# The fifth attention's core, regrouped: score blocks of one batch, 16 to a step, weighted sums one step later in TensorE's order

## The edit

The core of the fifth attention takes 8 steps instead of 32. A score block is now 64 by 64, of one batch alone, and two query heads lie above each other in the 128 partitions; a step takes half the heads of one tile, so that its 16 blocks of 128 by 64 make 1,024 columns in two PSUM banks. The two key heads of a pair lie in the upper and the lower 64 rows of the array and alternate. VectorE works on 1,024 columns at once: it adds the bias, takes the maxima, subtracts them and later sums the exponentials. ScalarE makes one exponential over the 1,024 columns, without bias and sum. GpSimd multiplies 1,024 columns, TensorE transposes 8 blocks of 128 by 128, and ScalarE copies the transposed blocks and the heads' outputs. The weighted sums are 8 matmuls of 64 keys by 256 columns in a step, in four quadrants of the array. TensorE's order is scores of step i+2, transposes of step i, weighted sums of step i-1. Queries are stored by batch in a layout `QT5[.., 8, batch, 128]`, and the bias table shrinks from 4,096 to 1,024 columns. The sixth attention keeps its functions; only its names and counts are adapted.

```diff
+        QT5 = area(0, 8, B, 2 * SEQ)
+        OT5 = area(0, 8, TT, 2 * P)
+        QT6 = OT6 = area(0, 16, TOK)
+        ALIBI = area(20480, 2, 8, SEQ)
-        PB5 = XNT[:, :, :]
-        PT5 = XN[:, 0:2, :]
+        PB5 = [area(21504 + 1024 * n, 1024) for n in range(3)]
+        PT5 = [XN[:, 2 * n:2 * n + 2, :].rearrange("p a n -> p (a n)") for n in range(2)]
...
+            # GpSimd
+            def core5(p):
+                for i in range(NSTEP[p]):
+                    pool.wait_ge(S("core_rl"), SOFT[p] + i + 1)
+                    v = PBS[p][i % 3].rearrange("p (u n) -> p u n", u=16)
+                    pool.tensor_tensor(v, v, LSUM[i % 2].unsqueeze(2).to_broadcast([P, 16, SEQ]),
+                                       ALU.mult).then_inc(S("core_pn"), 1)
...
+            # ScalarE
+            def core5(p):
+                def exps(i):
+                    act.wait_ge(S("unit_summed"), CORE[p] + i + 1)
+                    A(PBS[p][i % 3], PBS[p][i % 3], ACT.Exp).then_inc(S("unit_activated"), 1)
+                def turned(i):
+                    act.wait_ge(S("unit_used"), CORE[p] + i + 1)
+                    if i >= 2:
+                        act.wait_ge(S("core_pv"), SOFT[p] + NV[p] * (i - 1))
+                    A(PTS[p][i % 2], PSF[:, 2048:3072], ACT.Copy).then_inc(S("unit_evacuated"), 1)
+                def heads(i):
+                    for v in range(NV[p]):
+                        lo = head_banks(p, v)
+                        act.wait_ge(S("core_pv"), SOFT[p] + NV[p] * i + v + 1)
+                        for h in (0, 1):
+                            ins = A(head_rows(p, i, v)[:, :, h], PS[:, lo:lo + 2, :].rearrange("p b (k h q) -> p k h b q", k=4, h=2)[:, :, h],
+                                    ACT.Copy)
+                        ins.then_inc(S("core_oT"), 1)
+                for i in range(n):
+                    exps(i)
+                    if p == "d_" and i >= 2:
+                        heads(i - 2)
+                    if i >= 1:
+                        turned(i - 1)
...
+            # VectorE
+            def core5(p):
+                def totals(i):
+                    dve.wait_ge(S("unit_activated"), CORE[p] + i + 1)
+                    if i >= 2:
+                        dve.wait_ge(S("core_pn"), SOFT[p] + i - 1)
+                    link(V.tensor_reduce(LSUM[i % 2], PBS[p][i % 3].rearrange("p (u n) -> p u n", u=16), AX.X, ALU.add))
+                    V.reciprocal(LSUM[i % 2], LSUM[i % 2]).then_inc(S("core_rl"), 1)
+                for i in range(NSTEP[p]):
+                    lo = 1024 * (i % 2)
+                    pb = PBS[p][i % 3]
+                    dve.wait_ge(S("unit_projected"), CORE[p] + i + 1)
+                    if i >= 3:
+                        dve.wait_ge(S("unit_used"), CORE[p] + i - 2)
+                    if p == "d_":
+                        ins = V.tensor_tensor(pb.rearrange("p (u b n) -> p u b n", u=8, b=2),
+                                              PSF[:, lo:lo + 1024].rearrange("p (u b n) -> p u b n", u=8, b=2),
+                                              ALIBI[:, i % 2].unsqueeze(2).to_broadcast([P, 8, 2, SEQ]), ALU.add)
...
+                    ins.then_inc(S("unit_ready"), 1)
+                    if i >= 1:
+                        totals(i - 1)
+                    v = pb.rearrange("p (u n) -> p u n", u=16)
+                    dve.wait_ge(S("unit_ready"), CORE[p] + i + 1)
+                    link(V.tensor_reduce(MAX5, v, AX.X, ALU.max))
+                    V.tensor_tensor(v, v, MAX5.unsqueeze(2).to_broadcast([P, 16, SEQ]), ALU.subtract).then_inc(S("unit_summed"), 1)
+                totals(NSTEP[p] - 1)
...
+            # TensorE
+            def core5(p):
+                def score(i):
+                    if i >= 2:
+                        pe.wait_ge(S("unit_ready"), CORE[p] + i - 1)
+                    for m in (0, 1):
+                        for hp in (0, 1):
+                            for b in (0, 1):
+                                for h in (0, 1):
+                                    if p == "d_":
+                                        t, g = i // 2, 2 * (i % 2) + m
+                                        r, q, k = slice(64 * h, 64 * h + 64), 2 * g + hp, g
+                                        o = 256 * m + P * hp + SEQ * b
...
+                                    c = t * P + SEQ * b
+                                    ins = M(PS[:, 2 * (i % 2) + h, o:o + SEQ], QT5[r, q, 2 * t + b, :], KT5[r, k, c:c + SEQ],
+                                            start=True, stop=True)
+                    ins.then_inc(S("unit_projected"), 1)
+                def turn(i):
+                    pe.wait_ge(S("core_pn"), SOFT[p] + i + 1)
+                    if i >= 1:
+                        pe.wait_ge(S("unit_evacuated"), CORE[p] + i)
...
+                    for u in range(8):
+                        ins = nc.tensor.transpose(PS[:, 4 + u // 4, P * (u % 4):P * (u % 4) + P],
+                                                  PBS[p][i % 3][:, P * u:P * u + P], ident)
+                    ins.then_inc(S("unit_used"), 1)
+                def weigh(i):
+                    pe.wait_ge(S("unit_evacuated"), CORE[p] + i + 1)
+                    if i >= 1:
+                        pe.wait_ge(S("core_oT"), SOFT[p] + NV[p] * i)
+                    pt = PTS[p][i % 2]
+                    if p == "d_":
+                        t = i // 2
+                        for m in (0, 1):
+                            for h, b in ((0, 0), (1, 1), (0, 1), (1, 0)):
+                                g = 2 * (2 * (i % 2) + m) + h
+                                r = slice(SEQ * b, SEQ * b + SEQ)
+                                ins = M(PS[64 * h:64 * h + 64, 6 + b, 256 * m:256 * m + 256], V5[r, t, 64 * g:64 * g + 64],
+                                        pt[r, 512 * h + 256 * m:512 * h + 256 * m + 256], start=True, stop=True)
+                        ins.then_inc(S("core_pv"), 1)
...
+                score(0)
+                score(1)
+                for i in range(n):
+                    if i + 2 < n:
+                        score(i + 2)
+                    turn(i)
+                    if i:
+                        weigh(i - 1)
+                weigh(n - 1)
...
-            core("d_", 32, PB5, PT5, score5, weigh5, lambda i: max(0, i // 2 - 1) if i % 2 == 0 else 0)
+            core5("d_")
             pe.wait_ge(S("ld_o"), 16)
-            pe.wait_ge(S("core_oT"), 16)
+            pe.wait_ge(S("core_oT"), 8)
             to_rows("d_", OT5, WO5, 16)
```

More of the change, by code:

```diff
@@ L295, in build @@
         WO5 = area(12288, 16, C)
-        QT5 = area(0, 16, TOK)
+        QT5 = area(0, 8, B, 2 * SEQ)
         KT5 = area(8192, 4, TOK)
         V5 = area(10240, TT, C)
-        OT5 = QT5
-        ALIBI = area(20480, 8, 4, P)
+        OT5 = area(0, 8, TT, 2 * P)
+        QT6 = OT6 = area(0, 16, TOK)
+        ALIBI = area(20480, 2, 8, SEQ)
         ACC5 = area(41536, 2, 512)
@@ L303, in build @@
         RS5 = area(43072, 2, 512)
-        PB5 = XNT[:, :, :]
-        PT5 = XN[:, 0:2, :]
+        PB5 = [area(21504 + 1024 * n, 1024) for n in range(3)]
+        PT5 = [XN[:, 2 * n:2 * n + 2, :].rearrange("p a n -> p (a n)") for n in range(2)]
         HN6 = area(20480, TT, C)
+        PB6 = XNT[:, :, :]
         PT6 = area(41536, 2, 512)
@@ L317, in build @@
         NF = {"m0": NF0, "m1": NF1}
-        UNIT0 = {"m0": B * CT, "m1": B * CT + NQ * NF0 + 48}
+        UNIT0 = {"m0": B * CT, "m1": B * CT + NQ * NF0 + 24}
         TURN0 = {"m0": 0, "m1": NQ * NF0}
@@ L351, in build, with head_rows, head, head_banks @@
         ROWS = {p: TT * n for n, p in enumerate(("x_", "a_", "c_", "d_", "e_"))}
-        CORE = {"d_": B * CT + NQ * NF0, "e_": B * CT + NQ * NF0 + 32}
-        SOFT = {"d_": 0, "e_": 32}
-        HEADS_OUT = {"d_": 0, "e_": 16}
+        CORE = {"d_": B * CT + NQ * NF0, "e_": B * CT + NQ * NF0 + 8}
+        SOFT = {"d_": 0, "e_": 8}
+        HEADS_OUT = {"d_": 0, "e_": 8}
+        NSTEP = {"d_": 8}
+        NV = {"d_": 1}
+        PBS, PTS = {"d_": PB5}, {"d_": PT5}
+        LSUM = [l5.rearrange("p a n -> p (a n)"), rl5.rearrange("p a n -> p (a n)")]
+        MAX5 = nm5.rearrange("p a n -> p (a n)")
+        def head_rows(p, i, v):
+            t, k = i // 2, i % 2
+            return OT5[:, 4 * k:4 * k + 4, t, :].rearrange("p k (h b q) -> p k h b q", h=2, b=2)
+        def head(m):
+            if m >= 16:
+                return KT5[:, m - 16, :].rearrange("p (b n) -> p b n", b=B)
+            return QT5[:, m // 2, :, SEQ * (m % 2):SEQ * (m % 2) + SEQ]
+        def head_banks(p, v):
+            return 6
         block = ctx.enter_context(nc.Block())
@@ L651, in _ @@
             for m in range(20):
-                src = QT5[:, m, :] if m < 16 else KT5[:, m - 16, :]
-                acc = ACC5[:, m // 16, :]
+                src = head(m)
+                acc, sq = (x.rearrange("p (b n) -> p b n", b=B) for x in (ACC5[:, m // 16, :], SQ5))
```

(96 more changed lines are left out.)

## What the kernel has to compute

```python
# _L1_attn_ref; here bsz = 8, seqlen = 64
xq = _rms_norm(x @ wq.T, q_norm_w, EPS)      # 8 x 64 x 2048, 32 heads of 64
xk = _rms_norm(x @ wk.T, k_norm_w, EPS)      # 8 x 64 x 512, 8 heads of 64, each used by 4 query heads
xv = x @ wv.T
...
bias = jnp.where(allowed[None], alibi, -jnp.inf)      # causal, -slope * distance
scores = jnp.einsum('bhtd,bhsd->bhts', xq, xk) * scale + bias[None]
attn = jax.nn.softmax(scores, axis=-1)
out = jnp.einsum('bhts,bhsd->bhtd', attn, xv)
out = out.transpose(0, 2, 1, 3).reshape(bsz, seqlen, N_HEADS * HEAD_DIM)
return out @ wo.T
```

## The kernel as it stood

| | |
|---|---|
| median of three runs | 2917.11 us |
| the profiled execution's own time | 2918.5 us |
| its span in the trace | 2916.7 us |
| PE busy in the span | 2707.1 us (93%) |
| DVE busy | 1253.9 us (43%) |
| ACT busy | 1098.3 us (38%) |
| POOL busy | 812.2 us (28%) |
| share of PE in the chain that ended last | 61%, and "issue" 22% |

### Profiler output for the unedited kernel

One profiled execution on the slowest core, in us unless ns is written; L12 is line 12 of the kernel. 1 busy time (PEld: TensorE's weight loads), 2 busy tenths in 40 slices (PEclk: granted clock), 3 DMA queues, 4 the chain that ended last, 5 costly groups with the idle time before them and its releaser, 6 DMA issues.

```text
span 2916.7 us, 38489 instructions
## 1 busy us (share of the span) xinstructions
PE 2707.1 (93%) x13172; PEld 1967.2 (67%) x13172; DVE 1253.9 (43%) x2607; ACT 1098.3 (38%) x2445; POOL 812.2 (28%) x609
## 2 busy tenths in 40 slices
PE   8999999997599999999799999999999999888696
PEld 5888888874367777767577777777776455435375
DVE  4433333336533333345254446436446064364243
ACT  3555555542211111132254454455354155225111
POOL 2444444430000000026514413432440432152101
PEclk9999999998799999999799999999999999999798
DMA  4222222225333344342111011101102220102332
GB/s 184 92 89 93 87 93 86 94 79 182 150 125 128 157 174 173 129 169 73 63 46 46 25 42 38 43 23 45 44 15 102 94 82 1 58 1 87 137 120 98
DMA packets 62720, 260.12 MB, mean 89 GB/s; under 512 B 7168, under 2 KB 15488, under 8 KB 56976
## 3 DMA queue, kind: packets, MB, share of 16 engines
q1 hardware_dynamic: 60048, 250.22, 23.2%
q0 software_dynamic: 2560, 8.39, 0.9%
HBM read 237.08 MB, written 29.38 MB: 91 GB/s over the span
## 4 chain that ended last, share of the span: by engine, by line
PE 61%; issue 22%; POOL 8%; DVE 5%; ACT 2%; DMA 1%; POOLq 0%; SPq 0%; DVEq 0%; ACTq 0%
PE PS L1707 10%; PE PS L1647 8%; PE PS L1648 8%; PE PS L1649 8%; PE PS L1724 5%; PE PS L1663 5%; POOL ARENA L629 2%; POOL split L133 2%; PE PS L2084 2%; PE PS L2184 2%; POOL ARENA L631 2%; PE PS L2131 2%; PE PS L2122 2%; PE PS L1766 1%; PE PS L2112 1%
## 5 line engine op out<-in xcount | busy, mean ns | idle before, releaser
L133 POOL TENSOR_TENSOR split<-ARENA,split 128x512 fp32r<-128x512 f32 (+2 forms) x241 | 402.0, 1670 | 1322.4 <-ACT split L909 481.5
L1647 PE MATMUL PS<-split 128*128 128x512 f32 (+5 forms) x1716 | 678.5, 395 | 30.4 <-POOL split L133 23.5
L1648 PE MATMUL PS<-split 128*128 128x512 f32 (+5 forms) x1716 | 661.7, 386 | 0.0
L1649 PE MATMUL PS<-split 128*128 128x512 f32 (+5 forms) x1716 | 660.7, 385 | 0.0
L1707 PEld LDWEIGHTS PS<-ARENA 128*128 128x128 f32 x1680 | 318.2, 191 | 129.1 <-issue 97.6
L1647 PEld LDWEIGHTS PS<-split 128*128 128x128 f32 (+3 forms) x1716 | 321.6, 187 | 123.9 <-issue 35.8
L1707 PE MATMUL PS<-ARENA 128*128 x1680 | 393.5, 377 | 0.0
L1648 PEld LDWEIGHTS PS<-split 128*128 128x128 f32 (+3 forms) x1716 | 321.8, 188 | 69.8 <-issue 6.1
L1649 PEld LDWEIGHTS PS<-split 128*128 128x128 f32 (+3 forms) x1716 | 321.6, 187 | 68.2 <-issue 0.9
L721 ACT ACTIVATE XNT<-PS 128x128 f32<-128x128 f32 (+1 forms) x210 | 57.9, 276 | 515.6 <-PE PS L1707 515.6
L1724 PE MATMUL PS<-ARENA,XNT 128*128 (+1 forms) x420 | 214.9, 594 | 0.0
(11 more groups left out here) (300 smaller groups left out, 3859.4 us busy)
## 6 DMA issues: line engine op xcount, KB each, us to landing
ARENA<-in_m0w SPq DMA_DIRECT2D x88, 768.0 KB, 9.5
ARENA<-in_ctx SPq DMA_DIRECT2D x104, 512.0 KB, 3.5
ARENA<-in_m1w SPq DMA_DIRECT2D x24, 768.0 KB, 9.0
ARENA<-in_ctx SPq DMA_DIRECT2D x16, 1024.0 KB, 4.9
sorted_m<-in_zeros SPq DMA_DIRECT2D x2, 3840.0 KB, 24.8
ARENA<-in_ctx SPq DMA_DIRECT2D x8, 640.0 KB, 3.9
ARENA<-sorted_m SPq DMA_DIRECT2D x18, 256.0 KB, 4.3
result_m<-ARENA SPq DMA_DIRECT2D x18, 256.0 KB, 2.0
```

Of the source, the lines that this page charges most:

```text
L133: return eng.tensor_tensor(dst, src, hi.bitcast(F32), ALU.subtract)
L1647: M(out, a[0], b[0], start=start, stop=False)
L1648: M(out, a[0], b[1], start=False, stop=False)
L1649: return M(out, a[1], b[0], start=False, stop=stop)
```

## On the chip

Run time went down by 0.9%.

The kernel with the change takes 2892.18 us (median of five runs, 2887.32 to 2892.73), against 2917.11 us for the kernel before in the same comparison: a ratio of 0.991, with a 95% interval of 0.9898 to 0.9921, or 24.9 us less. The prediction was 2888 us, between 2877 and 2904.

The account below looks back on a forecast made before the run. TensorE was taken to bound the old core; in the new one VectorE and TensorE were nearly level. Ends 18 us plus seven periods of 6.2 gave 61 us against 90, 29 less: 2888 us, range 2877 to 2904.

Parts of the forecast that it names:

- TensorE bounds the old core, so removing its work shortens the path: Fifth attention's core: TensorE busy 87.0 of 90.0 us, a step every 2.67 us, so cutting its work saves time.
- Transposes 1.2, weighted sums 1.8, scores 2.2 to 4 us, together 5 to 7 us a step: TensorE's work in one new step, with 8 transposes instead of 16 and small matmuls overlapping: 5 to 7 us.
- way to a slower end: Core without overlap at the lower clock: 10.5 us a step, projection loses 15 us, about 2934 us; slower: chance 0.03.
- VectorE 5.2 us, some 6 beside GpSimd: VectorE in one new step: four 1,024-column passes of about 1.25 us plus a reciprocal, some 6 where GpSimd disturbs it.
- 6.2 us a step, VectorE and TensorE nearly level: Period of the new core's steps: 6.2 us expected, with the two engines needing nearly the same time.
- Filling and draining 18 us: Ends of the new core: about 18 us, since one step's chain is longer now.
- Seven steps: Seven periods of the new core at 6.2 us each, added to the ends to give 61 us.
- The projection moves forward unchanged: Output projection behind the core, 55 us: expected to start earlier and keep its length.

## Review

### Why the prediction was right, and where its sum was off

The main cause: the kernel is 24.9 us faster because TensorE, which set the old core's pace with 2.67 us a step or 10.7 us for four, now has 7.42 us of work for the same share at the lower clock and about 4 us at the full one, so that the core shrinks from 89.95 to 64.76 us. Its steps are now set by VectorE, 5.7 us, or by TensorE where the lower clock makes it the longer one. Two runs that put TensorE time back, and leave the other engines' work as it is, show that this time counts. With every matmul of the new core issued twice the core took 80.8 us and the kernel 2907.5 us: 10.7 of the 24.9 us were left. With the same score blocks in another order, first all in the upper half of the array and then all in the lower, the core took 79.3 us and the kernel 2906.4 us: 13.2 us were left.

- *TensorE bounds the old core, so removing its work shortens the path*: right, by the two runs just named, and the overlap of pieces in different halves carries about half of the gain by the second of them. But less work is not always a shorter path. When the old kernel was given half the score columns, half the transposes and half the weighted sums (so that half of the attention was left out), with the pieces of a step all in one half, it became 18.6 us slower: the clock stayed at the lower level, a step took 3.56 us instead of 2.67, and a 64-column piece took 0.2375 us, more than twice the 0.113 us of the changed kernel at that clock.
- *Transposes 1.2, weighted sums 1.8, scores 2.2 to 4 us, together 5 to 7 us a step*: measured 1.90, 1.91 and 3.61 us, together 7.42, at the lower clock (1.2 GHz). With long matmuls added, which kept the clock full, the small ones came to 1.0, 1.0 and 1.9 us, together 3.9. The prediction costed the pieces from rows at the full clock, where its weighted sums and scores were too large, and named the lower level only in its way to a slower end, with steps of 10.5 us. In fact the granted clock was 0.50 in the first 34.7 us of the core. That the sum lies between the two levels is luck.
- *VectorE 5.2 us, some 6 beside GpSimd*: measured 5.7 us from step to step. The subtraction took 1.95 us beside GpSimd's multiplication and 1.23 us in the one step in which GpSimd hadn't begun.
- *6.2 us a step, VectorE and TensorE nearly level*: six full steps averaged 37.22 / 6 = 6.20 us, some set by VectorE at 5.7, some by TensorE at up to 7.42. The agreement is partly luck: without the lower clock, which the forecast left out, the steps would have been VectorE's 5.7 us, as they were with the long matmuls added.
- *Filling and draining 18 us*: this is the mis-sized term. The first add of the bias, with which VectorE begins a step, starts 3.79 us after the first score, the next 3.65 us later, and from the last add to the projection 20.10 us pass; with the six steps that makes 64.76. Seven steps were forecast as 43.4 us and took 40.9; the ends took 23.9. The timeline of the last step shows where:

```profile
2412.14 1.94 PE L2249 MATMUL PS<-CONST,ARENA 128*128 128x128 f32 x8 [2.21 <-ACT XN L1103]
...
2416.07 1.08 ACT L1110 ACTIVATE ARENA<-PS 128x512 f32<-128x512 f32 x2 [4.07 <-PE PS L2264]
2417.04 1.03 ACT L1103 ACTIVATE XN<-PS 128x1024 f32<-128x1024 f32 x1
2418.12 1.99 PE L2264 MATMUL PS<-XN,ARENA 64*64 64x256 f32 x16 [2.12 <-ACT XN L1103]
```

  The last transposes (L2249) are done at 2414.1, but ScalarE's order puts the outputs of the step before (L1110) ahead of their copy (L1103), and those wait for weighted sums (L2264), so the copy starts at 2417.04, 3 us later. Another order wasn't tried. TensorE's pieces run at the lower clock there, at 1.94 and 1.99 us for what takes about 1.0 us at the full one.
- *The projection moves forward unchanged*: off by 1.7 us, 56.89 instead of 55.17, since its first matmuls ran at the lower clock (the granted clock of the stretch was 0.97 instead of 1.00).

The ends were 5.9 us too long and the seven steps 2.5 us too short, so that the core is 3.4 us longer than forecast, and the projection is 1.7 us longer. These 5.1 us go with the 4.2 us between 2888 and 2892.2, as far as one profiled execution can be held against a median: in the profiled executions the first score starts at times up to 6.6 us apart. The direction and the mechanism were right; the length of a step was met with some luck.

What stays open: why the clock falls. Old and new core start behind the same idle time of 3.27 us, and the old one ran at 0.96. Gaps in the core aren't the reason, since with the scores issued twice TensorE worked for 33.3 us without a gap at 0.50. Nor do the small pieces keep it low as such: with all of them issued twice it was 1.00 for 31.9 us in the later steps. With two 512-column matmuls of full height added to a step it was 1.00 from the second step's scores to the last. And it is only argued, not shown, that the larger instructions of ScalarE were needed too: the old core held 72.35 us of ScalarE work, more than the whole new core lasts.

### What to carry to other kernels

When small matmuls replace large ones, put neighbouring pieces into different halves or quadrants of the array: the order alone was worth 14.5 us of a 64.8 us core here. Cost such a stage at both levels of the TensorE clock, since this core of small pieces ran mostly at the lower one, where the old core ran at the full one, and look at the granted clock of the stretch before explaining a step. When steps get fewer and larger, count the way of the last one through all engines by itself: it was 20.1 of 64.8 us.

### What the runs showed of the hardware

- Overlap in the array. At the lower clock 32 pieces of 64 rows by 64 columns took 3.61 us with the halves alternating and 6.22 us with the halves in turn. Sixteen pieces of 256 columns in four quadrants took 1.91 us, 0.12 us each, where two full-height pieces of 256 columns, in the kernel before with half the work, took 1.05 us, 0.53 us each with the change to the next work in it. The Trainium skill, "TensorEngine Tiling (Array Packing)", section "Key Properties", says that different tiles load weights and multiply in parallel; the trace agrees, with a factor of 1.7 for the halves and, by these figures, 4.4 for the quadrants.
- VectorE beside GpSimd. The subtraction, with two operands from SBUF, took 1.95 us beside GpSimd and 1.23 us alone, and the reductions, with one, 1.16 to 1.22 us either way. The Trainium skill, "SBUF — State Buffer", section "SBUF: two separate sides", says that GpSimd and a VectorE operation with two SBUF inputs exclude each other through a port pair that they share. The trace agrees roughly: at 2367.91 us a subtraction began while GpSimd's multiplication still ran for 0.88 us, and it took 0.72 us longer than alone.
- Half of TensorE's work at half the clock. The old core with its work halved showed TensorE busy for 106.2 of 107.0 us at a granted clock of 0.50, and took 113.8 us, longer than the 89.95 us with all of the work. A busy TensorE is no sign of a full clock.
